# Node block numbers 18 at a load, and a token sum taken from the normalized rows, in a graph network kernel

**Trace summary.** The page is one execution under the profiler, slowest core; times in us unless marked ns, Lnnn a source line. Parts: engine busy times, 40 slices in busy tenths (PEclk is TensorE's granted clock), DMA queues, the critical chain, the costliest instruction groups (busy, mean ns, idle before and its releaser), DMA issues. The chain is left out here.

```text
span 6401.1 us, 74343 instructions
## 1 busy us (share of the span) xinstructions
PE 5079.6 (79%) x18968; PEld 3387.3 (53%) x18968; DVE 3503.1 (55%) x8574; ACT 2491.1 (39%) x6139; POOL 3266.8 (51%) x3404
## 2 busy tenths in 40 slices
PE   7999989999997888887628666666138888888876
PEld 3444445555554666666515444444126666666655
DVE  4222235555554666666476666666566666666642
ACT  2333345555552233333213111111026777777741
POOL 0000057777775666666402777777226555555510
PEclk9999989999998888888769888888568988889889
DMA  5433356666664333333323333333423333333314
GB/s 180 161 148 148 148 182 192 193 194 192 195 194 137 100 102 101 102 100 102 72 87 127 105 105 105 105 106 106 62 65 104 100 103 102 102 103 101 102 56 142
DMA packets 354491, 789.13 MB, mean 123 GB/s; under 512 B 85894, under 2 KB 179106, under 8 KB 353698
## 3 DMA queue, kind: packets, MB, share of 16 engines
q0 software_dynamic: 160960, 438.39, 24.7%
q1 hardware_dynamic: 163298, 241.21, 12.0%
q10 hardware_dynamic: 29824, 104.78, 4.2%
HBM read 513.71 MB, written 270.39 MB: 122 GB/s over the span
## 5 line engine op out<-in xcount | busy, mean ns | idle before, releaser
L724 POOL DMA_INDIRECT G<-hrel,TCI x1666 | 1639.2, 984 | 1280.5 <-POOLq L191 630.9
L775 DVE TENSOR_TENSOR R<-bank,R 128x257 f32 (+2 forms) x2498 | 1065.2, 426 | 1125.0 <-PE bank L767 355.7
L715 PE MATMUL bank<-R,SC 128*128 128x512 f32 x3136 | 1435.1, 596 | 5.6 <-ACT SC L852 3.7
L1708 POOL DMA_INDIRECT G<-vt,TSI x832 | 811.8, 976 | 777.3 <-DVE GS L1807 376.1
L1432 POOL DMA_INDIRECT G<-qt,TSI x832 | 787.6, 947 | 553.1 <-SPq L1418 300.0
L715 PEld LDWEIGHTS bank<-R,SC 128*128 128x128 f32 x3136 | 590.1, 191 | 563.2 <-issue 521.7
L1139 PE MATMUL bank<-G,OH 128*128 128x256 f32 x1666 | 559.0, 450 | 240.9 <-DVE R L775 215.5
L1925 PE MATMUL bank<-GS,OH 128*128 128x264 f32 x1664 | 583.0, 438 | 122.9 <-DVE R L775 113.3
L1456 PE MATMUL bank<-R,GS 128*128 x1664 | 543.1, 484 | 0.9
L1139 PEld LDWEIGHTS bank<-G,OH 128*128 128x128 f32 x1666 | 335.0, 223 | 339.3 <-DVE OH L1054 258.9
L1475 DVE TENSOR_TENSOR R<-bank,G 128x512 f32<-128x512 f32 x416 | 287.7, 692 | 360.2 <-DMA G<-qt,TSI 342.6
(11 more groups left out here) (403 smaller groups left out, 7186.4 us busy)
## 6 DMA issues: line engine op xcount, KB each, us to landing
hrel<-SC ACTq DMA_DIRECT2D x196, 512.0 KB, 2.6
hrel<-SC SPq DMA_DIRECT2D x196, 512.0 KB, 3.0
G<-hrel,TCI POOLq DMA_INDIRECT x1666
G<-qt,TSI POOLq DMA_INDIRECT x832
G<-vt,TSI POOLq DMA_INDIRECT x832, 2.9
x<-R SPq DMA_DIRECT2D x2, 6272.0 KB
R<-x SPq DMA_DIRECT2D x98, 128.0 KB, 2.7
wsl<-R SPq DMA_DIRECT2D x49, 256.0 KB, 2.8
```

Source lines behind the costliest of these rows:

```text
L715: last = pe.matmul(bank[:, :], ht[:, k, c, :], wt[:, c, 2 * p:2 * p + 2, :].rearrange("p r o -> p (r o)"), start=(c == 0), stop=(c == 1))
L724: g.indirect_dma_start(m.G[:, (s % BATCH) * D:(s % BATCH + 1) * D], None, rows, bass.IndirectOffsetOnAxis(ap=m.TCI[:, s:s + 1], axis=0)).t ...
L775: v.tensor_tensor(acc, banks[s % len(banks)][:, 0:width], acc, ALU.add).then_inc(added, 1)
L1708: g.indirect_dma_start(g8[:, st % BATCH, :], None, m.vt, bass.IndirectOffsetOnAxis(ap=m.TSI[:, st:st + 1], axis=0)).then_inc(landed[st % B ...
```

**Timings so far.**

- time, median of 3 runs (range): 6393.56 us (6391.1 to 6395.63)
- span of the profiled execution: 6401.1 us
- VectorE busy: 3503.1 us (55%)
- TensorE busy: 5079.6 us (79%)
- TensorE busy, 1500 to 1900 us (first sum): 399.52 us of 400, granted clock 1.00
- TensorE busy, 2300 to 2700 us (second sum): 322.89 us of 400, granted clock 0.86
- VectorE busy, 2300 to 2700 us: 259.89 us of 400
- TensorE busy, 5000 to 5500 us (value sum): 430.02 us of 500, granted clock 0.89
- VectorE and ScalarE busy, 5000 to 5500 us: 315.39 and 357.19 us

**Reference program.**

```python
summ = segment_sum(msg, dst)                  # two relational layers
...
he = (v[src] * sa[:, :, None]).reshape(-1, D)
agg = segment_sum(he, dst)                    # value sum of the attention layer
x = triplet_h + agg
y = gelu(layernorm(x) @ W_in + b_in) @ W_out + b_out
h = x + y
# slice attention: x is now the normalized h
fx = x @ W_fx + b_fx
weights = softmax(x_mid @ W_slice + b_slice)  # over 64 slices, for each of 8 heads
tokens = weights^T @ fx / (sum of weights)    # for each head
```

**Change tried.** All three sums load 18 numbers before step 0 of a block, the 17 of its steps and the number of the block itself; the table in SBUF is interleaved for that. The value sum multiplies the weights with the normalized rows, accumulated over all blocks in two banks, and applies W_fx once behind the sum. The bias of the logits is added by VectorE on the way out of PSUM, the bias of the FFN's output by GpSimd to the residual rows in `make_qkv`, which are then stored block by block in place of one store. The sum of the weights is made by GpSimd.

```diff
-def chunk_windows(nc, m, c):
-    lo, n = chunk(c)
-    return window_values(nc, m.win[0:1, lo:lo + n], mybir.EngineType.DVE)
+def block_windows(nc, m, i):
+    return window_values(nc, m.win[0:1, i * (SPI + 1):(i + 1) * (SPI + 1)], mybir.EngineType.DVE)
...
 # sum_and_product, second_sum, values_stage (VectorE)
-                    if r in (0, QUEUE) and st:
-                        win = chunk_windows(nc, m, st // SPI * 2 + (r > 0))
+                    if r == 0 and st:
+                        win = block_windows(nc, m, st // SPI)
...
-                    add_step(v, m, st, win[r % QUEUE], sums, D + 1, summed, added)
+                    add_step(v, m, st, win[r], sums, D + 1, summed, added)
...
-                    told, t = t, order_window(nc, m, i, mybir.EngineType.DVE)
+                    told, t = t, win[SPI]
...
 # make_qkv
-            s.dma_start(m.x2.rearrange("(t p) d -> p t d", p=P), m.HB).then_inc(x2_out, 16)
...
+                s.dma_start(m.x2[rows, :], xb[:, k, :]).then_inc(x_st[k], 16)
...
+                g.tensor_tensor(xb[:, t % 2, :], m.HB[:, t, :], b2, ALU.add).then_inc(xb_out, 1)
...
 # values_stage, GpSimd
+                g.tensor_tensor(e.wsum, e.wsum, e.wst[:, i % 2, :], ALU.add).then_inc(counted, 1)
...
 # ScalarE
-                        a.activation(e.fx[:, :, 0:P], psA[:, :].rearrange("p (j n) -> p j n", j=4), ACT.Copy).then_inc(fx_out, 1)
...
 # VectorE
+                v.tensor_tensor(e.lgb, psB[:, :], s_.bl, ALU.add).then_inc(biased, 1)
...
 # TensorE
-                            pe.matmul(psT[:, D:2 * D], m.ones[0:1, :], e.b2, start=True, stop=False)
...
-                        mm = pe.matmul(psA[:, :], e.ht2[:, c, :], s_.wf[:, c, :], start=(c == 0), stop=(c == 1))
...
-                        pe.matmul(psB[:, :], m.ones[0:1, :], s_.bl[0:1, :], start=True, stop=False)
...
-                        for j in range(4):
-                            mm = pe.matmul(token_bank(j), e.wst[:, i % 2, j * P:(j + 1) * P], e.fx[:, j, :],
-                                           start=False, stop=False, skip_group_check=True)
+                    if u in (44, 45):
+                        c = u - 44
...
+                        mm = pe.matmul(tokens[c][:, :], e.hs2[:, i % 2, c * P:(c + 1) * P], e.wst[:, i % 2, :], start=(i == 0), stop=(i == NT - 1))
...
+            for j in range(4):
+                for c in range(C2):
+                    mm = pe.matmul(psB[:, j * P:(j + 1) * P], s_.zt[:, c, j * P:(j + 1) * P], s_.wf[:, c, j * P:(j + 1) * P], start=(c == 0), stop=(c == 1))
```

More of the change, by code:

```diff
@@ L71, in recycle_semaphores @@
     m.semaphores = []
[L74 to L97, removed]
 def at(ap3, t):
@@ L295, in _ @@
             s.wait_ge(sc_stored, 48)
-            s.dma_start(m.win[:, :], m.wind.rearrange("(a s) -> a s", a=1)).then_inc(rows_in, 16)
+            s.dma_start(m.win3[:, :, 0:SPI], m.wind.rearrange("(a i s) -> a i s", a=1, s=SPI)).then_inc(rows_in, 16)
             for r in range(R):
@@ L392, in schedule @@
                     step(v.tensor_copy(rows, spare(t)[:, 0:4 * NT]))
-                    step(v.tensor_copy(m.ord[:, :], spare(t)[0:1, 3 * NT:4 * NT]))
+                    step(v.tensor_copy(m.win3[:, :, SPI], spare(t)[0:1, 3 * NT:4 * NT]))
                     for j in range(SJ):
@@ L685, in _ @@
             finish_moments(v, m, c, done, stats_in, root_done, 1, again)
[L688 to L701, removed]
 def staging(m):
@@ L778, in order_window @@
 def order_window(nc, m, i, engine):
-    return window_values(nc, m.ord[0:1, i:i + 1], engine)[0]
+    return window_values(nc, m.win[0:1, i * (SPI + 1) + SPI:(i + 1) * (SPI + 1)], engine)[0]
 PIECES = {2 + p * (SPI - 1) // 9: p for p in range(9)}
@@ L870, in _ @@
             onehot_chunk(v, m, 0, summed, onehot)
-            win, t, told = chunk_windows(nc, m, 0), None, None
+            win, t, told = block_windows(nc, m, 0), None, None
             for st in range(END):
@@ L1106, in _ @@
                 if st < STEPS:
-                    if r in (0, QUEUE) and st:
-                        win = chunk_windows(nc, m, st // SPI * 2 + (r > 0))
+                    if r == 0 and st:
+                        win = block_windows(nc, m, st // SPI)
                     if st + AHEAD < STEPS:
                         weighted_rows(st + AHEAD)
-                    add_step(v, m, st, win[r % QUEUE], sums, D, summed, added)
+                    add_step(v, m, st, win[r], sums, D, summed, added)
                     if r == SPI - 1:
-                        told, t = t, order_window(nc, m, st // SPI, mybir.EngineType.DVE)
+                        told, t = t, win[SPI]
                         v.wait_ge(added, st + 1)
@@ L1172, in _ @@
                         mm.then_inc(down, 1)
[L1175 to L1198, removed]
 def select_rows(nc, ctx, m):
@@ L1294, in make_qkv @@
         "loaded", "x2_out", "halfway", "staged", "turned", "turn_read", "product", "q_out", "kv_out", "scaled", "standardised"))
-    q_st, v_st, z_st = ([sem(f"{n}_stored{k}") for k in range(2)] for n in ("q", "v", "z"))
+    xb_out = sem("with_bias")
+    q_st, v_st, z_st, x_st = ([sem(f"{n}_stored{k}") for k in range(2)] for n in ("q", "v", "z", "x"))
     W = m.WT[:, 0:C2 * 3 * D].rearrange("p (c f) -> p c f", c=C2)
@@ L1302, in make_qkv @@
     zb = m.SC[:, 1536:1536 + 2 * D].rearrange("p (k d) -> p k d", k=2)
+    xb = m.SC[:, 2048:2048 + 2 * D].rearrange("p (k d) -> p k d", k=2)
+    b2 = m.WT[:, 2304:2304 + D]
     nm4 = m.tmp
@@ L1311, in _ @@
             s.dma_start(bq, a["L1_gnn_bqkv"].partition_broadcast(P)).then_inc(loaded, 16)
-            s.dma_start(m.x2.rearrange("(t p) d -> p t d", p=P), m.HB).then_inc(x2_out, 16)
+            s.dma_start(b2, a["L1_gnn_b_out"].partition_broadcast(P)).then_inc(x2_out, 16)
             for t in range(NT):
@@ L1317, in _ @@
                 s.dma_start(m.z4[rows, :], zb[:, k, :]).then_inc(z_st[k], 16)
+                s.wait_ge(xb_out, t + 1)
+                s.dma_start(m.x2[rows, :], xb[:, k, :]).then_inc(x_st[k], 16)
                 s.wait_ge(kv_out, t * 2 + 2)
@@ L1322, in _ @@
             s.wait_ge(x2_out, 16)
-            for st in (q_st, v_st, z_st):
+            for st in (q_st, v_st, z_st, x_st):
                 s.wait_ge(st[0], 16 * (NT // 2 + 1))
                 s.wait_ge(st[1], 16 * (NT // 2))
+        @block.gpsimd
+        def _(g):
+            g.wait_ge(x2_out, 16)
+            for t in range(NT):
+                if t >= 2:
+                    g.wait_ge(x_st[t % 2], 16 * (t // 2))
+                g.tensor_tensor(xb[:, t % 2, :], m.HB[:, t, :], b2, ALU.add).then_inc(xb_out, 1)
         @block.tensor
@@ L1448, in _ @@
                     turn(u + 1)
-                win = window_values(nc, m.win[0:1, U * u:U * u + U], mybir.EngineType.PE)
+                place = [st + st // SPI for st in range(U * u, U * u + U)]
+                win = window_values(nc, m.win[0:1, place[0]:place[-1] + 1], mybir.EngineType.PE)
                 pe.wait_ge(turn_out, u + 1)
@@ L1455, in _ @@
                     for k in range(2):
-                        mm = pe.matmul(m.ps[p % 4][:, k * D:(k + 1) * D], oht[:, u % 2, 2 * j + k, :], at(m.AGG3, win[2 * j + k])[:, 0:D],
+                        mm = pe.matmul(m.ps[p % 4][:, k * D:(k + 1) * D], oht[:, u % 2, 2 * j + k, :], at(m.AGG3, win[place[2 * j + k] - place[0]])[:, 0:D],
                                        start=True, stop=True)
@@ L1629, in _, with values_stage @@
                 mm.then_inc(unturned, 1)
-def values_stage(nc, ctx, m, affine, w1, b1, w2, b2):
+def values_stage(nc, ctx, m, affine, w1, b1, w2):
     sem = lambda n: semaphore(nc, m, f"vs_{n}")
@@ L1643, in values_stage @@
         "turned1", "turned2", "turn1_read", "turn2_read", "up", "gelu", "down", "y_read"))
-    mids, fx_out, logits, shifted, exp_out, made, tok = (sem(n) for n in (
-        "mids", "fx_out", "logits", "shifted", "exp", "weights", "tokens"))
+    logits, shifted, exp_out, made, tok, counted, biased = (sem(n) for n in (
+        "logits", "shifted", "exp", "weights", "tokens", "counted", "biased"))
     clear, join, quot, divisor, squared = sem("cleared"), sem("joined"), sem("quotient"), sem("divisor"), sem("squared")
@@ L1660, in values_stage @@
     sums, psT, psA, psB = m.ps[0:3], m.ps[3], m.ps[4], m.ps[5]
-    token_bank = lambda j: m.ps[6 + j // 2][:, (j % 2) * (P + 1):(j % 2 + 1) * (P + 1)]
-    fx2 = e.fx.rearrange("p j n -> p (j n)")
+    tokens = m.ps[6:8]
     lg3 = e.lg.rearrange("p (h g) -> p h g", h=H)
-    NLOADS = 6
-    END = NT * SPI + 46
+    NLOADS = 5
+    END = NT * SPI + 47
     def places(st):
@@ L1704, in _, with count @@
         def _(g):
+            def count(i):
+                g.wait_ge(made, H * (i + 1))
+                if i:
+                    g.wait_ge(counted, i)
+                g.tensor_tensor(e.wsum, e.wsum, e.wst[:, i % 2, :], ALU.add).then_inc(counted, 1)
+            g.memset(e.wsum, 0.0).then_inc(init, 1)
+            g.wait_ge(init, 1)
```

(95 more changed lines are left out.)

15 lines of the change are left out of this document (removed).

**Predicted.** The prediction took VectorE to bound the second sum's block boundary, with TensorE busy throughout the first sum. Second sum 90, first sum 10 and value sum -50 made +50 us: 6445 us, range 6270 to 6530.

**After the run.** New time over old: 1.0191, so slower.

| | before | changed |
|---|---|---|
| time, median | 6394.6 us (4 runs, 6391.1 to 6398.01) | 6517.23 us (4 runs, 6507.15 to 6520.23) |
| span of the profiled execution | 6401.1 us | 6505.4 us |

The ratio is 1.0191, 95% interval 1.0178 to 1.0204: the change makes the kernel 1.9% slower, by 122.6 us.

A forecast was written before the change was run, and what follows sets the result against it.

The forecast's parts named there:

- The time of a load grows with its numbers, about 0.2 us each, and the change saves hardly any of it.: VectorE's number loads: 9 at the boundary idle it 1.99 us, 8 in mid-block 1.50 us; about 0.2 us per number.
- Its third figure: Second sum, VectorE: a load of one number leaves only 0.16 us before the norm's first operation.
- Second sum, some 90 us.: Second sum, block boundary: the longer uncovered load adds nearly 2 us in each of 49 blocks, some 90 us.
- a gap of about 4 us there instead of 2: Second sum, block boundary: VectorE's gap grows to about 4 us as mid-block's covered load moves there.
- First sum, 0 to 20 us.: First sum, boundary: 2 us more about use up the four banks TensorE can run ahead; 0 to 20 us lost.
- Value sum, 40 to 60 us gained.: Value sum: TensorE sheds net 2.9 us per block, at most 140 us; less 2 us per block, 40 to 60 gained.
- 2 us back per block: Value sum, boundary: three banks, a longer load, a longer chain and one more VectorE operation give back 2 us per block.
- The load in mid-block is covered, the one at the boundary is not.: Second sum: TensorE covers the mid-block load of 8 with FFN products; at the boundary, out of banks, it waits 2.67 us.
- The other side: Loads hardly grow, boundaries stay, value sum keeps 2.9 us per block: about 6265 us; faster by over 0.2% got 0.34.
- ScalarE's and GpSimd's changes and the residual store are off the path.: ScalarE's and GpSimd's changes and the bias added ahead of the residual store: off the path, no term in the sum.

**Why the prediction was right in its direction and wrong in its size.**

The main cause: the change loads VectorE's block numbers 18 at once at the block boundary, where TensorE has run out of PSUM banks and waits for the next add. With the loads put back, and all else of the change kept, the kernel took 6375.76 us instead of 6517.23, so the loads cost some 140 us. The rest of the change, called the token part here (the token sum from the normalized rows, the biases, the sum of the weights), gained 15. With the same loads of 18 moved from the boundary to mid-block it took 6206.34 us. The step that failed worst is the value sum: forecast 40 to 60 us shorter, it got 39.8 us longer, because products taken from TensorE that were sized at 142 us shortened it by 14 us only.

- **"The time of a load grows with its numbers, about 0.2 us each, and the change saves hardly any of it."** Half right. It holds for loads that don't start at a multiple of 16 bytes: 1.85, 2.08 and 4.05 us for 8, 9 and 18 numbers in the second sum, 0.23 us each. Loads that start there take 0.61, 0.85 and 1.57 us. Half of the changed kernel's loads of 18 are of that kind: those of the blocks with an even number. The prediction took its price per number from two rows of the slow kind and did not see that there were two. Its third figure is no load: the 0.16 us in front of the norm's first operation also stand there in the changed kernel, which loads nothing at that place; the load of one number takes 0.31 us.
- **Second sum, some 90 us.** Mechanism right, size wrong by a factor of two: +46.4 us. The step that failed is "a gap of about 4 us there instead of 2", which was multiplied by 49 blocks. It was right for odd blocks (load 4.06 us, TensorE's wait 4.65 us) and wrong for even ones, whose load of 1.57 us was no longer than the old one. With the table moved so that no load was aligned, the second sum did take 1243 us, 100 us more than before.
- **First sum, 0 to 20 us.** It was +38.6 us. The prediction let the banks that TensorE can run ahead take up 2 us more. In odd blocks the long loads take 5.1 us here, and the time between the adds on either side of the boundary grows from 4.48 to 7.56 us, which is 3 us more. That is past what the banks take up: TensorE's edge products waited for VectorE's adds 24 times there, 41.0 us in all, against once and 1.7 us before. The even blocks lost nothing, at 22.09 us against 22.5 for a block before.
- **Value sum, 40 to 60 us gained.** It lost 39.8 us. Both terms of the step were off. The work taken from TensorE was sized about right (2.9 us per block forecast, 2.6 us by the busy times of two kernels that differ in it alone, at granted clocks of 0.84 and 0.83) and turned into time wrongly: with the loads as before, the token part shortened this sum by 14 us out of a possible 142. TensorE's busy time fell by 84 us only, as its granted clock fell from 0.89 to 0.84, and its idle time grew by 69 us, with its waits for VectorE's adds up from 65 to 133 us per 1000 us. Whether those waits come from banks that fill up sooner or from VectorE's 0.8 us more of work per block, and how far they lowered the clock, was not separated. And the longer loads cost 54 us here (1438.1 against 1383.9 us), where "2 us back per block" in 49 blocks would be 98.
- **The load in mid-block is covered, the one at the boundary is not.** Right, and the strongest of the steps. The changed kernel with its table rows at a stride of 20 words, so that every load starts at a multiple of 16 bytes, loads for 2 us less per block than the one before and is only 0.1% faster; the changed kernel with its load in mid-block has no load at the boundary and is 2.9% faster than the one before.
- **The other side: if the load hardly grows, the value sum keeps its 2.9 us per block and the time is about 6265 us.** With all loads aligned, the load at the boundary took 1.57 us, no longer than before, and the kernel 6386 us. So this failed at the same step as the forecast: the products taken from TensorE didn't become time. (6394 less 49 times 2.9 us would also be 6252, not 6265.)
- **ScalarE's and GpSimd's changes and the residual store are off the path.** Nothing contradicts it: with the loads put back the token part as a whole gained 0.26%. No run separates them.

The sum, +50 us, came from +90, +10 and -50; the two profiled executions, 104 us apart, show +46, +39 and +40, and -20 outside. The errors of the second and the first sum, -44 and +29 us, partly cancelled, which was luck. The large one is the value sum, 90 us in the wrong direction.

**What to carry to other kernels.**

Merging small transfers saves nothing by itself if it moves the cost from a covered place to one that is on the path; ask for each wait of the critical engine what stands directly ahead of it on the engine that it waits for. Load registers in a place where the other engines have work queued (here 6206 us instead of 6517), and start the table rows at a multiple of 16 bytes (6386 us instead of 6517). Work taken from the busiest engine is not worth its full time where that engine also waits (here 14 of 142 us): subtract what may only lengthen its waits, and look at the granted clock after.

**What the runs showed of the hardware.**

A register load by VectorE from SBUF goes at two speeds, by its start. In the second sum it took 0.23 us a number off a multiple of 16 bytes (8, 9, 18 numbers: 1.85, 2.08, 4.05 us) and 0.61, 0.85 and 1.57 us on it; one number took 0.31 us, and four aligned ones on TensorE 0.33 us. It looks as if aligned numbers came four at a time; the runs show the times, not the reason. The Trainium skill, page "SBUF — State Buffer", section "Specifications (TRN2)", gives SBUF lines of 16 bytes, each cross to a new one paying a penalty. That fits the boundary but not by itself the size: 18 words touch five such lines from an aligned start and from two words behind one, and took 1.57 and 4.05 us.

The start is not all. In the first sum the unaligned load of 18 took 5.1 us at the block boundary and 4.4 us in mid-block, and in mid-block many aligned ones took 1.9 us instead of 1.57. The DMA engines moved 186 to 193 GB/s there against 97 to 109 in the second sum, but since the place in the block matters too, and loads of up to 4.5 us are found in the value sum at 106 GB/s, the traffic alone doesn't explain it; the cause is open. The Trainium skill, page "DMA: Bandwidth & Descriptors", section "Latency and other measured facts", gives a floor of about 600 ns for a `tensor_load`; here a load of one number took 0.31 us, and the measurement decides.

TensorE's granted clock, in the mean of the value sum and between its two levels, was 0.89 in the kernel before, and fell to 0.84 both when 2.9 us of products per block went and when the work stayed and only the loads were changed, to 18 numbers at the boundary (one run). In both TensorE's waits for VectorE's adds had grown (from 65 us per 1000 us to 133 and to 80); which of its pauses brought the clock down was not separated.
